# Three norms and the quantising scale of the last layer, moved from VectorE to ScalarE

### Which function is being tuned?

```python
def _layernorm(x, axis=-1, eps=1e-05):
    m = jnp.mean(x, axis=axis, keepdims=True)
    v = jnp.var(x, axis=axis, keepdims=True)
    return (x - m) / jnp.sqrt(v + eps)
...
    # _L3_ffn_ref
    def activation_quant(x, num_bits=8):
        s = qp / jnp.clip(jnp.max(jnp.abs(xf), axis=-1, keepdims=True), EPS, None)
        return (jnp.clip(jnp.round(xf * s), qn, qp) / s).astype(x.dtype)
...
    h = jax.nn.silu(bit_linear(x, w_gate)) * bit_linear(x, w_up)
    h = rms_norm(h, ln_weight)
    return bit_linear(h, w_down)
...
x = x + _L3_attn_ref(_layernorm(x, axis=-1), L3_attn_Wq, L3_attn_Wk, L3_attn_Wv, L3_attn_Wg, L3_attn_Wp)
x = x + _L3_xattn_ref(_layernorm(x, axis=-1), ctx_2048, mask_BxS2_bk0)
x = x + _L3_ffn_ref(_layernorm(x, axis=-1), L3_ffn_w_gate, L3_ffn_w_up, L3_ffn_w_down, L3_ffn_ln_weight)
```

### What was edited?

The three norms of the last layer (lin, mem, bit) are applied by ScalarE as x * scale + shift, with shift = -mean * scale made by GpSimd in two more operations after the root. The first of the two passes of quantisation (times the scale, plus ROUND) goes to ScalarE as well. Their events move to semaphores of their own. In the lists of VectorE the steps lin_norm, mem_norm and bit_norm fall away; in ScalarE's list the new steps stand as shown.

```diff
@@ last_vector @@
-            def lin_norm(g):
-                dve.wait_ge(S["ln_rstd"], norms(9, g))
-                if g:
-                    dve.wait_ge(S["hT_psum"], hT_count(9, g - 1))
-                for j in range(GB):
-                    ins = dve.tensor_scalar(h[:, j, :], x[:, g * GB + j, :], mv[:, j, 0:1], rstd[:, j:j + 1], ALU.subtract,
-                                            ALU.mult)
-                ins.then_inc(S["h_ready"], 1)
...
             def bit_scaled(g):
+                dve.wait_ge(S["mem_normed"], 2 * g + 2)
                 dve.wait_ge(o.sem, o.now())
...
             def quantised(g, j):
-                inner, col = bit_in[:, j % 2, :], slice(j, j + 1)
-                dve.wait_ge(o.sem, o.now())
-                dve.tensor_scalar(inner, inner, bit_clip[:, col], ROUND, ALU.mult, ALU.add).then_inc(o.sem, o.one())
-                dve.wait_ge(o.sem, o.now())
+                inner = bit_in[:, j % 2, :]
+                dve.wait_ge(S["bit_scaled"], g * GB + (j + 1))
                 dve.tensor_scalar(bit_inq[:, j % 2, :], inner, ROUND, None, ALU.subtract).then_inc(S["bit_inq_ready"], 1)
...
@@ last_scalar @@
+            def normed(g, dst, scale, shift, ready):
+                for j in range(GB):
+                    ins = act.activation(dst[:, j, :], x[:, g * GB + j, :], ACT.Identity, bias=shift[:, j:j + 1],
+                                         scale=scale[:, j:j + 1])
+                ins.then_inc(S[ready], 1)
...
+            def bit_norm(g):
+                act.wait_ge(S["mem_rooted"], 2 * g + 2)
+                normed(g, mem_h, mem_rstd, mem_shift, "mem_normed")
...
+            def inner_scaled(g, j):
+                inner = bit_in[:, j % 2, :]
+                act.wait_ge(S["bit_clipped"], g * GB + (j + 1))
+                act.activation(inner, inner, ACT.Identity, bias=round_up, scale=bit_clip[:, j:j + 1])\
+                    .then_inc(S["bit_scaled"], 1)
...
                 when(gate, k - 2, 0)
+                when(inner_scaled, k - 3, 3)
                 when(squared, k - 2, 0)
                 when(inner_turned, k - 3, 3)
+                when(lin_norm, k)
+                when(mem_norm, k - 1)
                 when(lin_turned, k)
                 when(gate, k - 2, 1)
                 when(lin_queries, k, 0)
                 when(lin_queries, k, 1)
+                when(inner_scaled, k - 2, 0)
                 when(mem_turned, k - 1)
...
                 when(gate, k - 2, 2)
+                when(inner_scaled, k - 2, 1)
                 when(lin_values, k, 0)
                 when(squared, k - 2, 2)
+                when(bit_norm, k - 1)
                 when(lin_values, k, 1)
                 when(inner_turned, k - 2, 1)
                 when(lin_gates, k, 0)
                 when(gate, k - 2, 3)
+                when(inner_scaled, k - 2, 2)
                 when(lin_gates, k, 1)
...
@@ last_gpsimd @@
+            def shift(mean, scale, dst, ready):
+
+                pool.wait_ge(o.sem, o.now())
+                pool.tensor_tensor(dst, mean, scale, ALU.mult).then_inc(o.sem, o.one())
+                pool.wait_ge(o.sem, o.now())
+                pool.tensor_scalar(dst, dst, -1.0, None, ALU.mult).then_inc(S[ready], 1)
...
             def mem_root(g, nth):
...
-                pool.tensor_tensor(mem_rstd, mem_veps, half_neg[:, 0:GB], ALU.pow).then_inc(S["mem_rooted"], 1)
+                pool.tensor_tensor(mem_rstd, mem_veps, half_neg[:, 0:GB], ALU.pow).then_inc(o.sem, o.one())
+                shift(mem_mv[:, :, 0], mem_rstd, mem_shift, "mem_rooted")
```

More of the change, by code:

```diff
@@ L2289, in decoder @@
         mem_rstd = take(GB)
+        lin_shift = take(GB)
+        mem_shift = take(GB)
         bit_sum = st2[:, 32:35]
@@ L2310, in decoder @@
         bit_down_a = take(GB)
+        round_up = take(1)
         more("lin_psum", "lin_act", "lin_ready", "mem_psum", "mem_act", "mem_ready", "mem_stats", "mem_rooted",
@@ L2313, in decoder @@
              "bit_in_ready", "bit_ssq_ready", "bit_rms_ready", "bit_inq_ready", "bit_inT_psum", "bit_inT_ready",
-             "bit_down")
+             "mem_normed", "bit_down", "bit_clipped", "bit_scaled")
         SLOTS3 = G + 3
@@ L2320, in decoder @@
         MEM_ACT = {name: n + 1 for n, name in enumerate(["hT0", "hT1", "exp", "eT", "hqT0", "hqT1"])}
-        MEM_READY = {name: n + 1 for n, name in enumerate(["h", "max", "added0", "added1", "hq"])}
+        MEM_READY = {name: n + 1 for n, name in enumerate(["max", "added0", "added1", "hq"])}
         def lin_event(g, name):
@@ L2399, in mem_statistics @@
                 ins.then_inc(S["mem_stats"], 1)
[L2401 to L2405, removed]
             def mem_stats(g):
@@ L2409, in mem_stats @@
                 mem_statistics(g)
-            def mem_norm(g):
-                dve.wait_ge(S["mem_rooted"], 2 * g + 1)
-                mem_applied(g).then_inc(S["mem_ready"], 1)
             def mem_scaled(g):
@@ L2439, in bit_stats @@
                 mem_statistics(g)
-            def bit_norm(g):
-                dve.wait_ge(S["mem_rooted"], 2 * g + 2)
-                mem_applied(g).then_inc(o.sem, o.one())
             def bit_scaled(g):
+                dve.wait_ge(S["mem_normed"], 2 * g + 2)
                 dve.wait_ge(o.sem, o.now())
@@ L2491, in clipped @@
                 dve.tensor_scalar(bit_clip[:, col], bit_clip[:, col], bit_rms[:, col], QMAX, ALU.mult, ALU.mult)\
-                    .then_inc(o.sem, o.one())
+                    .then_inc(S["bit_clipped"], 1)
             def quantised(g, j):
-                inner, col = bit_in[:, j % 2, :], slice(j, j + 1)
-                dve.wait_ge(o.sem, o.now())
-                dve.tensor_scalar(inner, inner, bit_clip[:, col], ROUND, ALU.mult, ALU.add).then_inc(o.sem, o.one())
-                dve.wait_ge(o.sem, o.now())
+                inner = bit_in[:, j % 2, :]
+                dve.wait_ge(S["bit_scaled"], g * GB + (j + 1))
                 dve.tensor_scalar(bit_inq[:, j % 2, :], inner, ROUND, None, ALU.subtract).then_inc(S["bit_inq_ready"], 1)
@@ L2517, in memory_bias @@
                 dve.tensor_copy(identb[:, :], ident).then_inc(o.sem, o.one())
+                dve.memset(round_up, ROUND).then_inc(o.sem, o.one())
                 dve.wait_ge(o.sem, o.now())
@@ L2533, in last_vector @@
                 when(clipped, k - 3, 3)
-                when(lin_norm, k)
                 if k == 0:
@@ L2543, in last_vector @@
                 when(weighted, k - 2, 0)
-                when(mem_norm, k - 1)
                 when(clipped, k - 2, 0)
@@ L2563, in last_vector @@
                 when(weighted, k - 2, 2)
-                when(bit_norm, k - 1)
                 when(added, k - 2, 1)
@@ L2576, in last_scalar, with lin_norm, mem_norm @@
             act.wait_ge(S["x_done"], B * 9)
+            def normed(g, dst, scale, shift, ready):
[3 more added lines that the diff above has]
+                ins.then_inc(S[ready], 1)
+            def lin_norm(g):
+                act.wait_ge(S["ln_rstd"], norms(9, g))
+                if g:
+                    act.wait_ge(S["hT_psum"], hT_count(9, g - 1))
+                normed(g, h, rstd, lin_shift, "h_ready")
+            def mem_norm(g):
+                act.wait_ge(S["mem_rooted"], 2 * g + 1)
+                normed(g, mem_h, mem_rstd, mem_shift, "mem_normed")
+            def bit_norm(g):
+                act.wait_ge(S["mem_rooted"], 2 * g + 2)
+                normed(g, mem_h, mem_rstd, mem_shift, "mem_normed")
             def lin_turned(g):
@@ L2719, in mem_turn @@
             def mem_turn(g):
-                pe.wait_ge(S["mem_ready"], mem_done(g, "h"))
+                pe.wait_ge(S["mem_normed"], 2 * g + 1)
                 for c in range(KC):
@@ L2863, in lin_root @@
                 pool.wait_ge(o.sem, o.now())
-                pool.tensor_tensor(rstd[:, :], veps[:, :], half_neg[:, 0:GB], ALU.pow).then_inc(S["ln_rstd"], 1)
+                pool.tensor_tensor(rstd[:, :], veps[:, :], half_neg[:, 0:GB], ALU.pow).then_inc(o.sem, o.one())
+                shift(mv[:, :, 0], rstd[:, :], lin_shift, "ln_rstd")
             def mem_root(g, nth):
```

### What does the profiler show before the change?

How to read it: one execution, slowest core, us unless ns; L and a number is a source line. 1 busy time by engine, 2 the same in 40 slices (tenths; PEclk the granted TensorE clock), 3 DMA queues, 4 the chain that set the end, 5 groups by cost and what they waited for, 6 DMA issues and landing times.

```text
span 2149.7 us, 32483 instructions
## 1 busy us (share of the span) xinstructions
PE 1750.7 (81%) x11103; PEld 1296.5 (60%) x11114; DVE 1416.3 (66%) x2586; ACT 875.5 (41%) x1935; POOL 571.1 (27%) x575
## 2 busy tenths in 40 slices
PE   6885688799996799999999997895115899887864
PEld 3463466467763488887888884574113788755542
DVE  5987468599995565565556656798885422237886
ACT  3430127288893233332333330495232344343443
POOL 0003122333321354544455441231103200012111
PEclk9985799999997799999999998998556999989986
DMA  6000000000000244343333410000002000010000
GB/s 267 1 0 0 5 0 1 20 29 0 0 1 32 71 107 116 102 112 93 101 104 108 114 44 0 2 2 26 0 0 78 1 0 0 19 60 1 11 10 20
DMA packets 25964, 89.23 MB, mean 42 GB/s; under 512 B 5348, under 2 KB 5862, under 8 KB 23974
## 3 DMA queue, kind: packets, MB, share of 16 engines
q1 hardware_dynamic: 25894, 88.31, 13.7%
HBM read 85.16 MB, written 2.62 MB: 41 GB/s over the span
## 4 chain that ended last, share of the span: by engine, by line
PE 66%; DVE 15%; issue 9%; ACT 7%; POOL 3%; DMA 0%; DVEq 0%; POOLq 0%; ACTq 0%; SPq 0%
PE ps L1907 17%; PE ps L1920 8%; PE ps L319 4%; PE ps L1079 4%; PE ps L2239 4%; PE ps L2220 4%; PE ps L673 4%; PE ps L1088 3%; PE ps L1110 3%; ACT WORK L1252 3%; PE ps L1129 2%; PE ps L1487 1%; PE ps L741 1%; DVE h L254 1%; PE ps L303 1%
## 5 line engine op out<-in xcount | busy, mean ns | idle before, releaser
L1907 PE MATMUL ps<-hT_all,moe_cut 128*128 x1536 | 381.6, 397 | 0.0
L1907 PEld LDWEIGHTS ps<-hT_all,moe_cut 128*128 128x128 f32 x1536 | 281.6, 189 | 62.0 <-issue 3.0
L1252 ACT ACTIVATE WORK<-WORK 128x64 f32<-128x64 f32 (+1 forms) x896 | 250.8, 363 | 18.1 <-DVE WORK L1167 18.1
L1944 POOL TENSOR_TENSOR moe_cut<-bits,ones 128x512 fp32r<-128x512 f32 (+1 forms) x128 | 138.6, 1083 | 287.0 <-PE ps L1920 197.6
L1920 PEld LDWEIGHTS ps<-moe_cut,moe_in_cut 128*128 128x128 f32 x1536 | 199.6, 188 | 14.0 <-DVE moe_in_cut L1799 2.9
L1920 PE MATMUL ps<-moe_cut,moe_in_cut 128*128 128x256 f32 x1536 | 202.6, 281 | 2.5 <-DVE moe_in_cut L1799 2.5
L1799 DVE TENSOR_TENSOR moe_in_cut<-WORK,moe_in_cut 128x512 fp32r<-128x512 f32 x128 | 143.8, 1123 | 87.9 <-ACT moe_in_cut L1838 87.9
L1079 PE MATMUL ps<-WORK 128*128 128x512 f32 x320 | 169.2, 615 | 11.5 <-POOL WORK L1298 8.9
L1792 DVE TENSOR_TENSOR WORK<-WORK 128x512 f32<-128x512 f32 x128 | 88.7, 693 | 129.6 <-ACT WORK L1836 129.6
L1838 ACT CAST moe_in_cut<-WORK 128x512 fp32r<-128x512 f32 x128 | 79.4, 621 | 204.5 <-DVE WORK L1796 204.5
L1836 ACT ACTIVATE WORK<-ps 128x512 f32<-128x512 f32 x128 | 76.6, 598 | 183.7 <-PE ps L1907 182.3
(11 more groups left out here) (376 smaller groups left out, 3620.8 us busy)
## 6 DMA issues: line engine op xcount, KB each, us to landing
WORK<-moe_wT SPq DMA_DIRECT2D x128, 256.0 KB, 3.8
bits<-moe_weights SPq DMA_DIRECT2D x64, 384.0 KB, 4.3
WORK<-w_in SPq DMA_DIRECT2D x4, 1024.0 KB, 7.0
LATE<-w3f SPq DMA_DIRECT2D x1, 3072.0 KB, 11.9
ctx<-ctx_in SPq DMA_DIRECT2D x1, 2048.0 KB, 17.3
LATE<-f SPq DMA_DIRECT2D x1, 2048.0 KB, 22.4
ctxT<-ctxT_in SPq DMA_DIRECT2D x1, 2048.0 KB, 30.1
out<-x SPq DMA_DIRECT2D x4, 512.0 KB, 2.6
```

What stands on the lines that cost most here:

```text
L1252: ins = act.activation(row_of, row_of, ACT.Exp, bias=att_max[:, k % 4, a:a + 1])
L1907: ins = pe.matmul(ps[:, bank, :], cut[:, a, first:first + P], hT_parts[b][:, c, bass.ds(at, N)], start=(c == 0 and (a, b) == (0, 1)), stop ...
L1944: pool.tensor_tensor(high, moe_slot[n][:, part], ones[:, 0:1].to_broadcast([P, width]), ALU.mult)\
```

### What were the times without the change?

| | us |
|---|---|
| median of three runs | 2152.47 |
| the profiled execution | 2151.51 |
| its span, first to last instruction | 2149.7 |
| TensorE busy in 2025 to 2075 us (50 us) | 39.79 |
| VectorE busy there | 40.46 |
| ScalarE busy there | 25.11 |
| GpSimd busy there | 7.22 |
| VectorE busy in 2075 to 2125 us | 40.78 |
| ScalarE busy there | 20.99 |

### What happened to the run time?

New time over old: 1.0113, so slower.

The changed kernel takes 2178.38 us, median of four runs (2175.25 to 2178.88), against 2152.39 us before. The medians differ by 26.0 us. The ratio is estimated from all of the runs and need not equal the quotient of the medians: it is 1.0113, with a 95% interval of 1.0095 to 1.0131, or 24 us. The change made the kernel slower. The profiled execution has a span of 2177.1 us against 2149.7 us, 27.4 us more.

The account below looks back on a forecast made before the run. It took TensorE and VectorE to alternate on the last layer's chain of waits, with places in ScalarE's list deciding. Slots 1 to 4 at about 0, +8, +6, +2 and tail about 0 gave +16 us: 2168 us, range 2154 to 2179.

Parts of the forecast that it names:

- the main mechanism: Last layer: the place of the new norms in ScalarE's strictly ordered list decides, since copies then wait behind them.
- The bit norm ahead of the copy: Slot 3: value activation and copy releasing the down product wait behind the bit norm, so the copy ends 6 us later.
- The memory norm ahead of the copies of hT: Both hT copies wait behind the memory norm; query product starts 1.5 us later in slot 3, up to 5 in slot 2.
- The sum by slots: Last layer: slot 1 about 0, slot 2 +8, slot 3 +6, slot 4 +2, tail about 0, together +16 us.
- two stalls of 5 and 6 us: Delays forecast for the query product, up to 5 us, and for the down product's copy, 6 us.
- The relief: VectorE, freed of 4.5 to 7 us a slot by the moved norms and passes, gives back part.
- The length of a norm and of a pass: On ScalarE a norm takes 4 x 0.4 = 1.6 us and a quantising pass 1.06 us.
- The shift at 0.6 us: GpSimd's two small dependent operations added to each root take some 0.6 us.
- The pass: Quantisation: 0.67 us leaves VectorE; 0.4 us longer on ScalarE, but two of four hide behind a product; tail about 0.
- The granted clock held at its old value: Whole forecast: the +16 us assumed an unchanged TensorE clock.
- The other side, 2143 us: Rival: VectorE's queue sets each slot; 3 to 4 us come through in slots 1 to 3; chance of faster 0.11.

### Why was the prediction right, and where its sum was off?

The prediction said 2168 us, slower, in 2154 to 2179 us; the measured 2178.38 us lies 0.6 us inside the upper edge. The direction and the main mechanism held. The sum was too small, 16 us for 26, and that the time still lies in the range is in part luck. The slots spoken of below are counted from the first gate activation of one to that of the next; slot 2 runs from 1959 to 2006 us before the change, slot 3 to 2060, slot 4 to 2103.

**The main cause.** ScalarE works through a fixed list, and the change put two norms that wait for GpSimd ahead of copies that were ready and that TensorE needed. With the bit norm and the memory norm moved behind those copies, and nothing else altered, the kernel took 2154.45 us against 2153.98 us before (ratio 0.9998) instead of 2178.38 us. TensorE's wait for the copy ahead of the down products was 6.6 us before, 25.3 us with the change and 6.6 us with the moves. The time of before is reached by two things that cancel: with the norms at those same places and the quantising pass left on VectorE the kernel lost 7.0 us (2162.55 against 2155.55), and the pass alone gained 6.2 (2147.79 against 2153.98).

**The bit norm ahead of the copy: right.** It was forecast to delay the down product by 6 us in slot 3. TensorE's wait for the copy there became 7.50 us where it had been 1.10 us, 6.4 us more. With the bit norm alone moved behind the copy the kernel took 2162.89 us, 15.5 us back, the larger of the two parts.

**The memory norm ahead of the copies of hT: right for slot 2, wrong for slot 3.** With it alone moved behind these copies the kernel took 2170.24 us, 8.1 us back. The forecast was that the query product starts up to 5 us later in slot 2 and 1.5 us later in slot 3. In slot 2 it started 5.8 us later, counted from the gate (5.36 us behind it before, 11.16 after). In slot 3 the query activations came 2.2 us later (2019.67 against 2039.40 us, less 17.5 us), but the memory norm is not the cause there: no waiting of TensorE for the copies of hT shows, its 3.1 us of new waiting were for the linear norm, and with the memory norm moved the slot was no shorter (61.1 us for 60.8). The move gave its time back in slots 0 and 1 (3.5 us) and in slot 2 (3.7 us).

**The sum by slots: too small, and this is the step that failed.** Forecast were 0, 8, 6, 2 and 0 us for slots 0 and 1, 2, 3, 4 and the tail; measured 1.3, 12.7, 7.1, 4.5 and -1.8, together 23.8 us for 16. Slot 2 seems to have been set at two stalls of 5 and 6 us less 3 us of relief, as VectorE's list gets shorter. TensorE's time in that slot shows which terms were off:

| TensorE in slot 2 | before, us | after, us | more |
|---|---|---|---|
| waits for the copy ahead of the down product | 1.1 | 7.5 | 6.4 |
| waits for the copies of hT | 0 | 2.2 | 2.2 |
| waits to turn h | 1.0 | 3.1 | 2.1 |
| waits for VectorE's quantisation | 3.0 | 2.2 | -0.8 |
| busy | 40.79 | 43.69 | 2.9 |

Together that is 12.8 us for the 12.7 measured. The kernel with both norms moved is busy for 40.73 us here, at 0.96. The relief was mis-sized: 0.8 us for 3, and as the same 2.2 us stand in the kernel with the pass alone, they belong to the pass and not to the norms. VectorE was indeed busy for less time (39.01 to 33.09 us), but that shortened no other wait of TensorE there. In slots 3 and 4 the wait for the quantisation fell by 2.7 and 5.8 us. Two terms had been put at nothing. The linear norm stands behind other steps of ScalarE's list, and TensorE waits for it; over the layer that wait went from 9.2 to 16.3 us. And TensorE was busy longer for the same work, at a mean granted clock of 0.86 for 0.96. Even where the copies are not held up, the relief by the norms doesn't pay: with the norms alone on ScalarE, the bit norm and the memory norm behind the copies, the kernel took 2162.55 us against 2155.55 us (ratio 1.0041). How much of this is the linear norm's place stays open, as no run moved it.

**The length of a norm and of a pass: too small.** They were set at 1.6 us and 1.06 us from neighbouring activations, and took 2.07 us and 1.23 us. The pass that leaves VectorE was set at 0.67 us, where its instruction takes 0.745. The neighbours had at most one operand held as a column of 128 values, the new ones have two, bias and scale. The Trainium skill, page "ScalarE: Activation LUTs", section "What ACT_TABLE_LOAD costs", states 186 ns + 0.833 ns per element for an activation with a constant scale and bias, and about 93 ns more for each such column operand. An estimate from that page is 186 + 0.833 x 256 + 2 x 93 = 585 ns for an instruction of a norm, where the trace has 588, and 1225 ns for a pass, where it has 1230: the trace agrees. In the forecast delay of 6 us this is 0.5 us.

**The shift at 0.6 us: right.** From the end of the root to the start of the norm it takes 0.63 us in slot 3 (2063.43 to 2064.06), without which the norm could have begun about 0.6 us earlier.

**The pass: undervalued.** It was taken to be worth nothing in the tail and little before it. The tail gained 1.8 us, and the pass alone brought the kernel to 2147.79 us against 2153.98 us (ratio 0.9967). There VectorE's list was shorter by 11.9 us and VectorE waited 5.7 us for ScalarE's passes. So the change held a gain of 6 us inside a loss of 26: with the norms alone, at the places of the change, the kernel took 2186.4 us against 2155.55 us.

**The granted clock held at its old value: wrong.** In 2025 to 2075 us the mean was 0.93 before and 0.83 after, with longer idle times of TensorE between its products; the projections (128 x 512) took 718 ns on average for 678. Over 96 of them that is 3.7 us (55.1 against 51.4), and with both norms moved it was 690 ns. One such product of eight parts in slot 2 took 3.70 us before, at a granted clock of 1.00, and 5.40 us after, at 0.69, behind 3.1 and 2.2 us of idle time of TensorE. Set against the kernel with both norms moved, slots 2, 3 and 4 of the changed kernel are 11.6, 7.0 and 4.6 us longer, and of that TensorE's busy time is 3.0, 0.5 and 2.6 us: about 6 of 23 us went by slower products, and the rest by waits. No run held the clock fixed, so this split is read from traces and not tested.

**The other side, 2143 us, with VectorE's list setting each slot: fell.** No kernel with the norms on ScalarE ended below the one before; the best was the one with both moved, at the same time as before.

The 3.5 us by which the profiled execution was late ahead of the last layer were not forecast. They lie in unchanged code, and their cause stays open beyond the one reading that the granted clock in 80 to 130 us was 1.00 before and 0.93 after; that stretch was 0.93 to 0.97 in every other kernel profiled, also in those that lost nothing.

### What carries over to other kernels?

An engine with slack on average is not free at each moment: before a step is put into its list, look up when the step's input arrives and what ready work stands right behind it. A step that waits for a late result belongs behind the copies that feed the busiest engine; two steps, moved by one or two places, decided 24 us here. Moving a step also changes who waits at its old and its new place: the linear norm, which stayed behind other steps of ScalarE's list, came late too, and TensorE waited 7 us more for it. Test the parts of a combined change alone, since one part may hide a gain: the pass of 745 ns moved to ScalarE was worth 0.33% by itself.

### What did the runs show of the hardware?

In these traces GpSimd and VectorE slow each other, and ScalarE's norm is not touched. While GpSimd rounded weights in slot 1, the norm on VectorE took 4.71 us where it takes 1.38 us in slot 3; on ScalarE it took 2.07 us under the same rounding, as it does elsewhere. These are the two rows, from the timelines of before and after:

```profile
1915.73 4.71 DVE L2403 TENSOR_SCALAR LATE<-x,WORK 128x256 f32<-128x256 f32 x4 [1.40 <-POOL WORK L2870]
```

```profile
1919.93 2.07 ACT L2557 ACTIVATE LATE<-x,WORK 128x256 f32<-128x256 f32 x4 [2.67 <-POOL WORK L2873]
```

The other way round, GpSimd's small addition of epsilon took 1.09 us instead of 0.20 us where VectorE ran a product of two SBUF operands at the same time. Both cases stand in the changed kernel, the first row in slot 1 without such a product beside it:

```profile
1918.01 0.20 POOL L2886 TENSOR_TENSOR WORK<-WORK,epsilons 128x4 f32<-128x4 f32 x1 [2.86 <-DVE WORK L2392]
```

```profile
2061.09 1.19 DVE L2457 TENSOR_TENSOR WORK<-WORK,wide 128x1024 f32<-128x1024 f32 x1
2061.25 1.09 POOL L2886 TENSOR_TENSOR WORK<-WORK,epsilons 128x4 f32<-128x4 f32 x1 [13.27 <-DVE WORK L2392]
```

The Trainium skill, page "GPSIMD Engine Reference", section "1. Specifications", states that GpSimd's SBUF interfaces are shared with VectorE and that they contend where a VectorE instruction has two SBUF inputs or is in a mode with two ports. The slow addition agrees with the case of two inputs. The slow norm has one SBUF tensor as input, and no run here shows in which mode it ran.
